# Half searches of the second tile between the threshold steps of the first, thresholds by halves of heads, and unit 3 copied behind unit 2

### Which function is being tuned?

```python
s = x * rsqrt(mean(x * x) + 1e-5) * norm_w
q = (s @ wq).reshape(tokens, 8, 2, 128)            # 8 heads, two halves each
sim = einsum('thpd,hkpd->pthk', q, keys)           # 32 keys a half
s1, i1 = top_k(sim[0], 16)
s2, i2 = top_k(sim[1], 16)
scores, pick = top_k(s1[..., :, None] + s2[..., None, :], 16)   # 16 of 1024 pairs a head
hidden = gelu(einsum('td,thkd->thk', s, expert_down[idx])) * relu(scores)
out = einsum('thk,thkd->td', hidden, expert_up[idx])
x = x + tanh(g_ffn[1]) * out
```

### What was edited?

VectorE's order changes around both thresholds. Tile 1's first eight half searches are put around tile 0's `near` and `threshold`; units 2 and 3 are selected before tile 1's other half searches; unit 4 is selected ahead of `best_half(1)`, and unit 7 between tile 1's two tail steps. Tile 1's search rounds take heads 4 to 7 first, and its `near` and `threshold` become two each, for heads 4 to 7 and heads 0 to 3. ScalarE copies unit 3 right behind unit 2, takes the hidden values of tile 1 ahead of `low_of(1)`, and forms unit 0's mask ahead of unit 7's copy. GpSimd forms unit 9's pair sums ahead of tile 1's candidates and unit 11's after unit 12's. TensorE's order follows these.

```diff
-POOL_UNITS = (0, 1, 8, 9, 10, 11, 12)
+POOL_UNITS = (0, 1, 8, 9, 10, 12, 11)
-SUM_ORDER = ((2, 3, 4, 5, 6, 7, 0, 1), (15, 13, 14, 8, 10, 11, 12, 9))
+SUM_ORDER = ((2, 3, 4, 5, 6, 7, 0, 1), (15, 13, 14, 10, 8, 11, 12, 9))
+HALF_ORDER = ((0, 1), (1, 0))
...
             pairs(8)
+            pairs(9)
             candidates(1)
             gate_scale()
-            pairs(9)
             pairs(10)
-            pairs(11)
             masked(0)
             tail_candidates(1)
             masked(1)
             pairs(12)
+            pairs(11)
             masked(8)
...
             hidden_units(1, 0)
+            hidden_units(1, 1)
             less(1, sim_hm[:, 1, :, 1, :], mid_ready, low_mm)
-            hidden_units(1, 1)
             pe.wait_ge(selected, chosen(2))
             pairs(4)
             pe.wait_ge(lo_ready, 2)
             pairs(5)
+            pe.wait_ge(selected, chosen(3))
+            pairs(6)
             pe.wait_ge(hidden_ready, 2)
             sum_head(2)
-            pe.wait_ge(selected, chosen(3))
-            pairs(6)
...
             sum_head(14)
+            sum_head(10)
             sum_head(8)
-            sum_head(10)
...
-                act.wait_ge(theta_ready, t + 1)
+                act.wait_ge(theta_ready, (1, 3)[t])
...
             read_pairs(2)
+            read_pairs(3)
             mid_of(1)
+            hidden_units(1)
             low_of(1)
-            read_pairs(3)
-            hidden_units(1)
             read_pairs(4)
             read_pairs(5)
             slack_of(1)
             below(0)
             read_pairs(6)
+            mask_of(0)
             read_pairs(7)
-            mask_of(0)
...
-            def second_round(t, j):
+            def second_round(t, j, between=None):
...
-                for h in heads(j):
+                for h in heads(HALF_ORDER[t][j]):
                     i = nc.vector.max(second9[:, t, h, 0:8], cand[:, t, h, :])
+                    if between and h == 1:
+                        between()
...
+            def near(t, hs, rounds, nth):
+
+                if nth < 2:
+                    dve.wait_ge(slack_ready, t + 1)
+                dve.wait_ge(second_done, rounds)
+                nc.vector.tensor_reduce(near2[:, t, hs, 0], second9[:, t, hs, 7:9], AX.X,
+                                        ALU.add).then_inc(near_ready, 1)
+
+            def threshold(t, hs, nth):
+
+                dve.wait_ge(near_ready, nth + 1)
+                nc.vector.tensor_reduce(theta[:, t, hs], near2[:, t, hs], AX.X, ALU.max).then_inc(theta_ready, 1)
...
-                dve.wait_ge(theta_ready, t + 1)
+                dve.wait_ge(theta_ready, 1 if t == 0 else (2 if h >= HALF else 3))
...
             best_halves(0, 1)
+            tails(0, 0)
             best_half(0)
             mean_square_of_tile(1)
-            tails(0, 0)
             tails(0, 1)
...
-            near(0)
-            threshold(0)
+
+            every, late, first = slice(0, HEADS), slice(HALF, HEADS), slice(0, HALF)
+            dve.wait_ge(sim_ready, SIM_PARTS[1][0])
+            carry(LN_COUNT + 2)
+            best_of(1, (0, 1))
+            near(0, every, 2, 0)
+            best_of(1, (2, 3, 4))
+            threshold(0, every, 0)
+            best_of(1, (5, 6, 7)).then_inc(top8_found, 1)
             select(2)
-            best_halves(1, 0)
+            select(3)
             best_halves(1, 1)
+            select(4)
             best_half(1)
-            for u in range(3, 8):
-                select(u)
+            select(5)
+            select(6)
             tails(1, 0)
+            select(7)
             tails(1, 1)
             first_round(1, 0)
             first_round(1, 1)
             without_first(1, 0)
             without_first(1, 1)
             second_round(1, 0)
-            second_round(1, 1)
-            near(1)
-            threshold(1)
+            second_round(1, 1, lambda: near(1, late, 3, 1))
+            threshold(1, late, 1)
+            near(1, first, 4, 2)
             select(15)
+            threshold(1, first, 2)
             weigh(0, 0)
             select(13)
             select(14)
```

More of the change, by code:

```diff
@@ L1303, in _, with best_of @@
             mean_square_of_tile(0)
+            def best_of(t, rows):
+                s4 = sim[:, t, :].rearrange("p (h q k) -> p h q k", q=2, k=NK)
+                for r in rows:
+                    i = nc.vector.max(top8[:, t, r, :], s4[:, r // 2, r % 2, :])
+                return i
             def best_halves(t, j):
-                s4 = sim[:, t, :].rearrange("p (h q k) -> p h q k", q=2, k=NK)
                 dve.wait_ge(sim_ready, SIM_PARTS[t][j])
                 carry(LN_COUNT + 2 * t + j)
-                for h in heads(j):
-                    for q in range(2):
-                        i = nc.vector.max(top8[:, t, 2 * h + q, :], s4[:, h, q, :])
-                i.then_inc(top8_found, 1)
+                best_of(t, range(j * HEADS, (j + 1) * HEADS)).then_inc(top8_found, 1)
             def tails(t, j):
```

### What did one profiled run look like?

One profiled execution on the slowest core, in us unless ns is written; L12 is line 12 of the kernel. 1 busy time (PEld: TensorE's weight loads), 2 busy tenths in 40 slices (PEclk: granted clock), 3 DMA queues, 4 the chain that ended last, 5 costly groups with the idle time before them and its releaser, 6 DMA issues.

```text
span 76.5 us, 1957 instructions; the slowest of 8 cores (75.8 to 76.5 us)
## 1 busy us (share of the span) xinstructions
PE 67.0 (88%) x531; PEld 54.9 (72%) x531; DVE 59.5 (78%) x278; ACT 42.5 (56%) x80; POOL 34.6 (45%) x50
## 2 busy tenths in 40 slices
PE   1998999989896988998699899979999878999970
PEld 1987778878695976477558667627947767999960
DVE  1373366888887887664789979999999889999930
ACT  0704356699579835536699997959989170000000
POOL 4525600015000003201878999599999999200000
DMA  0756799996000000000000000000000000000001
GB/s 0 207 133 158 227 239 185 354 312 183 4 4 0 0 0 9 0 0 4 0 0 0 4 9 4 0 0 0 0 0 0 0 9 0 0 4 0 18 16 34
DMA packets 5408, 4.05 MB, mean 53 GB/s; under 512 B 277, under 2 KB 5014, under 8 KB 5398
## 3 DMA queue, kind: packets, MB, share of 16 engines
q1 hardware_dynamic: 5110, 3.80, 18.0%
q10 hardware_dynamic: 288, 0.13, 0.6%
HBM read 3.80 MB, written 0.13 MB: 51 GB/s over the span
## 4 chain that ended last, share of the span: by engine, by line
PE 37%; issue 16%; DVE 14%; POOL 12%; ACT 10%; DMA 6%; DVEq 1%; ACTq 1%; POOLq 0%
PE work L709 8%; DMA w_in<-in_L_xattn_WQ 6%; POOL weight L378 6%; POOL weight L398 4%; PE summed L723 3%; PE ring L723 3%; DVE top L1314 2%; DVE hh L1229 2%; ACT sim_hm L802 2%; ACT sim L802 2%; DVE gw L1387 2%; PE summed L431 2%; ACT splitT L802 1%; PE ring L649 1%; POOL cand L362 1%
## 5 line engine op out<-in xcount | busy, mean ns | idle before, releaser
L378 POOL TENSOR_TENSOR weight<-sim 128x1024 f32<-128x1024 f32 (+1 forms) x8 | 13.4, 1697 | 0.0
L329 POOL TENSOR_TENSOR rstd<-var_eps,mhalf 128x1 f32<-128x1 f32 x4 | 2.3, 572 | 16.5 <-DVE var_eps L1086 12.8
L709 PE MATMUL summed<-ident,weight 128*128 128x128 f32 x64 | 7.8, 273 | 0.5 <-POOL weight L398 0.5
L431 PE MATMUL summed<-warm_in 128*128 128x128 bf16 x63 | 6.8, 278 | 1.6 <-DVE warm_in L1042 1.6
L709 PEld LDWEIGHTS summed<-ident,weight 128*128 128x128 f32 x64 | 7.1, 141 | 1.3 <-issue 0.9
L709 PE MATMUL work<-ident,weight 128*128 128x128 f32 x64 | 7.3, 273 | 0.1
L431 PEld LDWEIGHTS summed<-warm_in 128*128 128x128 bf16 x63 | 6.0, 130 | 1.9 <-issue 1.6
L709 PEld LDWEIGHTS work<-ident,weight 128*128 128x128 f32 x64 | 7.0, 141 | 0.3 <-issue 0.3
L398 POOL TENSOR_TENSOR weight<-weight,mask 128x1024 uint32<-128x1024 uint32 x3 | 7.1, 2364 | 0.0
L1378 DVE SCALAR_TENSOR_TENSOR weight<-ring,theta,weight 128x1024 f32<-128x1024 f32 x5 | 6.3, 1279 | 0.2 <-ACT weight L802 0.2
L806 ACT ACT_TABLE_LOAD x4 | 5.1, 1283 | 2.2 <-DVE warm_in L1042 2.1
(11 more groups left out here) (227 smaller groups left out, 168.9 us busy)
## 6 DMA issues: line engine op xcount, KB each, us to landing
wq_in<-in_L_ffn_wq SPq DMA_DIRECT2D x2, 512.0 KB, 8.9
down_in<-in_L_ffn_expert_down SPq DMA_DIRECT2D x1, 512.0 KB, 10.9
up<-in_L_ffn_expert_up SPq DMA_DIRECT2D x1, 512.0 KB, 11.4
ffn_in<-in_L_ffn_w_gate SPq DMA_DIRECT2D x1, 256.0 KB, 5.2
ffn_in<-in_L_ffn_w_up SPq DMA_DIRECT2D x1, 256.0 KB, 6.8
ffn_in<-in_L_ffn_w_down SPq DMA_DIRECT2D x1, 256.0 KB, 5.3
keys_in<-in_L_ffn_keys SPq DMA_DIRECT2D x1, 256.0 KB, 6.4
xin<-in_x SPq DMA_DIRECT2D x1, 128.0 KB, 2.8
```

Of the source, the lines that this page charges most:

```text
L329: tt(rstd[:, t:t + 1], var_eps[:, t:t + 1], mhalf[:, t:t + 1], ALU.pow).then_inc(rstd_ready, 1)
L378: return tt(weight[:, u, a * NK:b * NK].rearrange("p (i j) -> p i j", j=NK), half[:, 0, a:b].unsqueeze(2).broadcast_to([P, b - a, NK]), ha ...
L431: mm(to, warm_in[:], warm_in[:], start=True, stop=True, skip_group_check=True)
L709: last = mm(sums[t][:, c, :], weight[:, u, c * P:(c + 1) * P], ident[:], start=(at == 0 and c % 4 == 0), stop=(at == HEADS - 1 and c % 4 = ...
```

### How fast was the old version?

| | us |
|---|---|
| median of 3 runs (lowest, highest) | 77.72 (77.52, 78.15) |
| the profiled execution's own time | 78.01 |
| its span in the trace (slowest of 8 cores) | 76.5 |
| PE (TensorE) busy | 67.0 |
| DVE (VectorE) busy | 59.5 |
| ACT (ScalarE) busy | 42.5 |
| POOL (GpSimd) busy | 34.6 |

### What was expected?

VectorE was taken to decide when the fixed chain behind tile 1's threshold starts; about 0.6 us of savings, less about 0.3 us of waits for ScalarE, left about 0.3 us: 77.4 us, range 76.8 to 78.1.

### Faster or slower?

About level: a run takes 0.45% less time than it did.

| | before | changed |
|---|---|---|
| median (us), 20 runs each | 77.76 | 77.47 |
| ratio to before, 95% interval | | 0.9955 (0.994 to 0.997) |
| span of the profiled execution's slowest core | 76.5 | 75.8 |

The changed kernel is 0.45% faster, about 0.35 us: less than 1%, but clear of the uncertainty. A few executions with a lower granted clock on one core or die stand outside this comparison.

What follows compares the result with a forecast made beforehand.

Steps and rivals of the forecast that it cites:

- within 1%: Whole kernel: the forecast's middle outcome, a time within 1% of the kernel before, chance 0.72.
- What bounds the end: Behind tile 1's threshold: the end moves by what the start of the fixed chain moves, and VectorE decides that start.
- a fixed chain: Unit 15's selection at 61.26, tile 0's weighing at 62.66, its projection, seven sums and last projection, on an unresting TensorE.
- What GpSimd does for the end: GpSimd's masks: unit 9 fills a 0.98 us wait, unit 11's pairs, about 1.9 us, leave their path; the side comes free.
- The two threshold steps of tile 1: VectorE, near step to unit 15's selection: 0.54 us falls to about 0.35 with heads 4 to 7 finished inside the last round.
- 0.24, 0.18 and 0.19: VectorE savings: gaps of 0.24 before unit 2's and 0.18 us before unit 6's selection, 0.19 from tile 1's threshold steps.
- the 0.6 us: VectorE: the sum of its savings by itself, some 0.6 us, before ScalarE's waits are taken off.
- the 0.1 given back: Ahead of the weighing: the late threshold of heads 0 to 3 gives back some 0.1 us of the threshold saving.
- ScalarE's chain: ScalarE's late slack step, near 51.0, then copies of units 6 and 7: VectorE waits about 0.3 us before those units.
- the gaps around tile 0's threshold: VectorE's idle gaps that could be saved: 0.24 us before unit 2's selection and 0.18 us before unit 6's.
- The feared other side: ScalarE's hidden values, slack, mask and unit 7 copy delay unit 7's selection over 1 us, moving tile 1's search: 78.6 us.

### Why was the prediction right in size, and where its sum failed?

The prediction said 77.4 us, faster by 0.3 us; 77.47 us was measured, a ratio of 0.9955. The direction, the size and "within 1%" came true, but in part by luck: two errors of the sum cancelled to a good part. It expected some 0.3 us up to the weighing of tile 0 and nothing lost behind it, and 0.79 us were won and 0.43 us lost, by start times in the traces counted from tile 0's second search round, whose start did not move. The main cause of the gain is GpSimd's new order, 0.44 of the 0.79 us; the main cause of the loss is that a selection on VectorE and a product on GpSimd, both on data in SBUF, came to lie over each other.

- **What bounds the end: right up to the weighing, wrong behind it.** The step was: behind tile 1's threshold stands a fixed chain on a TensorE that no longer rests, so the end moves by what its start moves. The stretch from tile 0's weighing to tile 1's grew from 8.82 to 9.25 us. VectorE's selection of unit 10 (it sets to zero what lies below the threshold) has both inputs in SBUF, and GpSimd's product of unit 8 with its mask ran over its first 0.63 us; it took 1.71 us instead of 1.28, and what follows came later by that, on VectorE, which has no pause from there to tile 1's weighing, and on TensorE, which waited for it. With that product left out the selection took 1.28 us and the kernel 76.99 us; with a useless further product laid over it in the kernel before it took 2.77 us and the kernel 79.16. This is why 0.79 us won became 0.36. The Trainium skill, page "SBUF — State Buffer", section "Who interferes with whom", states that a VectorE instruction with two SBUF inputs contends with a GpSimd instruction that reads SBUF, and one with at most one SBUF input, outside the 2-port modes, does not. By that rule the trace agrees on both sides: unit 14's selection, from PSUM and SBUF, took 1.27 us under the same product. The page also states, in its section "SBUF: two separate sides", that whichever of the two starts first has the shared ports for its whole instruction and the other is blocked. The traces agree but for some 0.20 us: the selection ended 1.08 us after the product's end, and not its full 1.28, in three kernels, with 0.48, 0.63 and 1.69 us of product left at its start.

- **What GpSimd does for the end: missed.** The prediction saw that GpSimd's new order clears the way of its masks, called that side free, gave it no gain and let VectorE decide. In truth GpSimd gave the largest part that can be isolated. In the kernel before, VectorE's second search round of tile 1 waited for GpSimd's tail candidates (they started at 58.39 and lasted 0.64 us, the second round started at 59.23), 0.24 us that the sum did not hold; and the weighing came 1.40 us after unit 15's selection, as unit 1's sum still ran, where 1.20 is enough. With GpSimd's new order alone in the kernel before, 0.44 us were won up to the weighing; with the rest of the change and GpSimd's old order the whole stretch to the end was 0.50 us longer than before.

- **The two threshold steps of tile 1: right, a little undersized.** The prediction had 0.19 us for finishing heads 4 to 7 inside the last round; the stretch from the second round to unit 15's selection shrank from 2.04 to 1.73 us, by 0.31. Of the late threshold of heads 0 to 3 it said that it gives 0.1 us back ahead of the weighing; it does (1.27 us where 1.20 are enough), but that was not its price. The mask of unit 8 needs this threshold, and behind unit 15's selection it came over a microsecond later, which pushed the product into unit 10's selection. With that threshold step put ahead of unit 15's selection the weighing came 0.19 us later, the collision was gone, and the kernel took 77.17 us. The adding up was loose, too: the gains named with a number, 0.24, 0.18 and 0.19, are the 0.6 us by themselves, and the 0.1 given back was not taken off them. VectorE gained two operations (280 instead of 278), not three.

- **ScalarE's chain: right in effect, wrong in place.** The prediction saw 0.3 of the 0.42 us that the gaps around tile 0's threshold could give eaten by ScalarE, through waits before units 6 and 7. The stretch gained 0.11 us, about what that leaves. But VectorE waited only 0.13 us before unit 6 and not at all before unit 7; its long wait, 0.55 us, stood before unit 4: ScalarE took the hidden values of tile 1 first, after waiting 0.43 us for TensorE, and copied unit 4 behind them.

The feared other side, a ScalarE chain that holds unit 7 back by over 1 us, did not happen: unit 7's selection started 0.01 us after the step ahead of it had ended.

### What carries over to other kernels?

When one engine is moved forward, look at what the others have in flight at its new place, and ask for every pair where their inputs lie: here one VectorE operation of the same shape took 1.27 us under GpSimd's product with one input in PSUM, and 1.56 to 2.77 us with both in SBUF. Such a loss does not stand in the trace as a wait but as a longer instruction, so compare the durations of equal instructions before looking at gaps. And a short step (0.15 us) that feeds a long chain on other engines (mask, product, sum) should stand ahead of the long operation that does not need it, even where it delays that one a little.

### What did the runs show of the hardware?

- A selection on VectorE with both inputs in SBUF, alone 1.28 us, that started under a GpSimd product on SBUF took 1.56, 1.71 and 2.77 us with 0.48, 0.63 and 1.69 us of the product left, and in each of the three it ended 1.08 us after the product's recorded end. With 0.19 us left, in the changed kernel with GpSimd's old order, it took its usual 1.28 us. So the price was what was left of the product less 0.20 us. Where the 0.20 us come from stays open; spans on GpSimd are rough.
- GpSimd's product itself took 2.35 to 2.39 us whether or not a selection lay beside it. The opposite case, a product that starts while such a selection runs, did not occur.
- From an anchor on, the eight cores repeated their schedule within 0.05 us, while they reached the anchor 0.6 to 2.4 us apart, by the trace. Differences of 0.1 us in a kernel of 77 us could be read so, where medians of runs scatter by more.
